# A decoder layer: the loop bodies of all five engines in another order

## What was changed

The calls in the bodies of SyncE, TensorE, ScalarE, VectorE and GpSimd stand in another order. Some calls name an earlier or later batch than before, which moves them by whole turns, some write to another of the three shared banks, and TensorE's depth is 6 where it was 5. In the parts of ScalarE and VectorE below, the lines taken out are left out; they are the same calls in the old order.

```diff
@@ -447,21 +447,21 @@
                 b, p = functools.partial(Batch, u), functools.partial(Pair, u)
                 if isinstance(u, int) and 2 <= u < 2 + N_EMPTY:
                     empty_slots(u - 2)
-                place_keys(b(-3))
-                write_queries(p(-1))
+                write_keys(p(-2))
+                place_queries(b(-4))
+                load_xN(b(-5))
+                place_keys(b(-4))
                 load_cT(b(-5))
                 if isinstance(u, int) and u in (18, 19):
                     load_expert(u - 18)
+                place_queries(b(-3))
                 load_xN(b(-4))
-                store(b(-10))
+                place_keys(b(-3))
+                load_cT(b(-4))
+                store(b(-12))
                 load_xT(p(0))
-                write_keys(p(-1))
-                load_xN(b(-3))
-                place_queries(b(-2))
-                load_cT(b(-4))
-                place_keys(b(-2))
-                place_queries(b(-1))
-                store(b(-9))
+                store(b(-11))
+                write_queries(p(-1))
             turns(sp, body, 6)
...
@@ -728,60 +728,60 @@
             def body(u):
                 b, p = functools.partial(Batch, u), functools.partial(Pair, u)
-                context_values(b(-7), M0, (e_qh, b(-7)))
-                turn(b(-5), 2)
-                scores(b(-4), 0)
-                scores(b(-4), 1)
-                cross_scores(b(-7), M1, (d_lg, b(-10)), (e_x1T, b(-7)))
-                context(b(-6), M0, (e_vh, b(-7)), (d_ql, p(-1)))
-                cross_out(b(-8), M2, (d_z1, b(-6)), (e_o, b(-8)))
-                latent(p(-1), M1, (d_B, b(-7)), (d_lat, p(-2)))
+                places(p(-6), M1, (e_qh, b(-7)), (e_x2T, b(-10)), (d_pose, p(-7)))
+                weigh_cross(b(-8), M2, (e_BT, b(-8)))
+                cross_scores(b(-7), M0, (d_z1, b(-6)), (e_vh, b(-7)))
+                context(b(-6), M2, (e_o, b(-8)), (d_ql, p(-1)))
+                cross_out(b(-8), M1, (d_pose, p(-6)), (e_qh, b(-7)))
+                logits(b(-10), M0, (d_B, b(-7)), (d_z2, b(-9)))
                 turn(b(-5), 3)
-                values(b(-3), M2, (d_z2, b(-8)), (d_z1, b(-6)), (e_v, b(-4)))
-                context_values(b(-6), M0, (e_kv, b(-6)))
+                turn_x2(b(-9), M2, (e_kv, b(-6)), (e_o, b(-8)), (e_x2T, b(-11)))
                 scores(b(-4), 2)
+                values(b(-3), M0, (d_lg, b(-10)), (d_B, b(-7)), (d_z1, b(-6)), (e_v, b(-4)))
+                latent(p(-1), M1, (d_z2, b(-8)), (d_lat, p(-2)))
                 scores(b(-4), 3)
-                turn(b(-4), 0)
-                turn_x2(b(-9), M1, (d_lat, p(-1)), (d_B, b(-7)), (d_lg, b(-10)))
-                keys(p(-1), M0, (e_vh, b(-6)), (d_ql, p(-1)))
                 weigh(b(-5), 0)
                 weigh(b(-5), 1)
                 weigh(b(-5), 2)
                 weigh(b(-5), 3)
-                turn_x1(b(-6), M0, (d_kl, p(-1)), (e_vh, b(-6)))
+                turn_cross(b(-7), M1, (d_lat, p(-1)), (d_z2, b(-8)))
+                keys(p(-1), M2, (e_x2T, b(-9)), (e_kv, b(-6)), (d_ql, p(-1)))
                 scores(b(-3), 0)
-                turn_cross(b(-7), M1, (e_x2T, b(-9)), (d_lat, p(-1)))
+                turn(b(-4), 0)
+                scores(b(-3), 1)
+                logits(b(-9), M0, (e_v, b(-3)), (d_lg, b(-10)))
+                weigh_cross(b(-7), M1, (e_BT, b(-7)))
                 turn(b(-4), 1)
-                logits(b(-9), M2, (e_v, b(-3)), (d_z2, b(-8)), (d_lg, b(-11)))
-                cross_query(b(-6), M0, (e_x1T, b(-6)))
-                scores(b(-3), 1)
+                turn_x1(b(-6), M0, (d_lg, b(-9)), (e_v, b(-3)))
                 turn(b(-4), 2)
-                weigh_cross(b(-7), M1, (e_BT, b(-7)))
-                cross_scores(b(-6), M2, (d_lg, b(-9)), (e_v, b(-3)))
-                out_proj(b(-5), M0, (e_qh, b(-6)))
-                context(b(-5), M1, (e_o, b(-7)), (d_lat, p(-1)))
+                out_proj(b(-5), M1, (e_o, b(-7)), (d_lat, p(-1)))
+                cross_query(b(-6), M2, (d_kl, p(-1)), (e_x2T, b(-9)))
+                cross_out(b(-7), M0, (e_x1T, b(-6)), (d_lg, b(-9)))
                 turn(b(-4), 3)
+                turn_x2(b(-8), M1, (d_z1, b(-5)), (e_o, b(-7)))
                 scores(b(-3), 2)
-                cross_out(b(-7), M0, (d_z1, b(-5)), (e_vh, b(-7)))
-                turn_cross(b(-6), M2, (d_B, b(-6)))
-                places(p(-5), M1, (e_kv, b(-5)), (e_o, b(-7)), (e_x2T, b(-9)))
-                scores(b(-3), 3)
+                context(b(-5), M2, (e_qh, b(-6)))
+                context_values(b(-6), M1, (e_x2T, b(-8)), (d_z1, b(-5)))
+                cross_scores(b(-6), M0, (d_z2, b(-7)), (e_x1T, b(-6)))
                 weigh(b(-4), 0)
                 weigh(b(-4), 1)
                 weigh(b(-4), 2)
                 weigh(b(-4), 3)
-                values(b(-2), M2, (e_BT, b(-6)), (e_v, b(-3)))
-                queries(p(0), M0, (d_z2, b(-7)), (d_z1, b(-5)), (d_kl, p(-1)))
+                values(b(-2), M0, (d_B, b(-6)), (e_v, b(-3)))
+                turn_x1(b(-5), M1, (e_vh, b(-6)))
+                queries(p(0), M2, (e_kv, b(-5)), (d_kl, p(-1)))
                 turn(b(-3), 0)
-                turn_x1(b(-5), M1, (d_pose, p(-5)), (e_kv, b(-5)))
-                weigh_cross(b(-6), M2, (e_v, b(-2)), (e_BT, b(-6)))
                 turn(b(-3), 1)
-                turn_x2(b(-8), M1, (e_x1T, b(-5)), (d_pose, p(-5)))
-                cross_query(b(-5), M0, (d_ql, p(0)), (d_z2, b(-7)))
-                out_proj(b(-4), M2, (e_o, b(-6)), (e_v, b(-2)))
-                logits(b(-8), M1, (e_x2T, b(-8)))
-
-            turns(pe, body, 5)
+                context_values(b(-5), M0, (e_v, b(-2)), (d_B, b(-6)))
+                scores(b(-3), 3)
+                cross_query(b(-5), M1, (e_x1T, b(-5)))
+                turn_cross(b(-6), M2, (d_ql, p(0)), (e_kv, b(-5)))
+                out_proj(b(-4), M0, (e_vh, b(-5)), (e_v, b(-2)))
+                turn(b(-3), 2)
+                scores(b(-2), 0)
+                scores(b(-2), 1)
+
+            turns(pe, body, 6)
             for s_, n in ((d_z1, B), (d_z2, B), (d_max, Q * B), (e_PT, Q * B), (d_aT, B), (d_pose, B // 2), (d_B, B), (d_lg, B), (e_o, B), (e_x2T, B)):
                 pe.wait_ge(s_, n)
...
@@ -998,50 +998,50 @@
             def body(u):
                 b, p = functools.partial(Batch, u), functools.partial(Pair, u)
+                put_context(b(-6), M2)
+                cross_exp(b(-7))
+                put_turned(b(-5), 3)
+                exponents(b(-4), 0)
+                normalise_first(b(-6))
+                exponents(b(-4), 1)
+                put_x2T(b(-9), M2)
+                exponents(b(-4), 2)
+                put_values(b(-3), M0)
+                put_turned_cross(b(-7), M1)
+                normalise_third(b(-10))
+                put_turned(b(-4), 0)
                 put_row(b(-10))
+                put_cross(b(-7), M1)
+                put_x1T(b(-6), M0)
                 put_turned(b(-4), 1)
...
                 exponents(b(-4), 3)
                 normalise_second(b(-8))
+                routing_exp(p(-5))
+                put_cross_query(b(-6), M2)
                 put_turned(b(-4), 2)
+                put_x2T(b(-8), M1)
+                put_turned(b(-4), 3)
+                normalise_first(b(-5))
+                put_context_values(b(-6), M1)
+                exponents(b(-3), 0)
+                put_context(b(-5), M2)
+                exponents(b(-3), 1)
+                put_values(b(-2), M0)
+                put_x1T(b(-5), M1)
+                put_queries(p(0), M2)
                 cross_exp(b(-6))
...
+                put_context_values(b(-5), M0)
                 put_turned(b(-3), 0)
                 exponents(b(-3), 2)
...
+                put_cross_query(b(-5), M1)
+                put_turned_cross(b(-6), M2)
+                normalise_third(b(-9))
+                put_turned(b(-3), 1)
+                put_row(b(-9))
+                put_cross(b(-6), M2)
+                normalise_second(b(-7))
                 exponents(b(-3), 3)
...
                 put_turned(b(-3), 2)
...
             turns(act, body, 5)
...
@@ -1322,62 +1322,62 @@
             def body(u):
                 b, p = functools.partial(Batch, u), functools.partial(Pair, u)
...
+                put_low_queries(p(0), M2)
                 choices(p(-5))
...
+                weighted(b(-4))
+                moments(3, b(-8))
                 maxima(b(-3), 3)
...
+                first_residual(b(-4), M0)
+                stats(1, b(-4))
+                put_places(p(-5), M1)
+                maxima(b(-2), 0)
+                positions(p(-5))
                 count(p(-5), 0)
...
                 overflow(p(-5))
                 slot_bases(p(-5))
+                cross_sums(b(-6))
+                put_slots(p(-5))
+                put_gates(p(-5))
+                moments(1, b(-4))
+                masked_scores(b(-5), M0)
                 put_tokens(p(-5))
...
```

(95 more changed lines are left out.)

## The computation

```python
# 1: self attention, 16 heads of 16
q = x @ W_q
latent = (x @ W_k + x @ W_v) @ W_down_kv
k_rec, v_rec = latent @ W_up_k, latent @ W_up_v
scores = einsum(q, k_rec) / sqrt(256) * decay
x = layernorm(x + (softmax(scores) @ v_rec) @ W_o)
# 2: cross attention, one head of 64, on a context of 361 rows
scores = (x @ Wq.T + bq) @ (ctx @ Wk.T + bk).T / 8, masked
x = layernorm(x + (softmax(scores) @ (ctx @ Wv.T + bv)) @ Wo.T + bo)
# 3: 16 experts, the best one for each token, 200 places in each expert
score = softmax(x @ Wg + bg); gate = max(score); idx = argmax(score)
h = relu(buf @ W1 + b1); y = h @ W2 + b2          # by expert
x = layernorm(x + y[idx, place] * gate)           # a token without a place keeps x
```

## Baseline

| | |
|---|---|
| time, median of 3 | 616.05 us |
| the profiled execution's own time | 616.01 us |
| its span in the profile | 614.2 us |
| TensorE busy | 560.1 us (91%) |
| VectorE busy | 457.8 us (75%) |
| ScalarE busy | 378.0 us (62%) |
| GpSimd busy | 328.4 us (53%) |
| mean granted TensorE clock | 0.953 |

### One profiled run, no edit

How to read it: one execution, slowest core, us unless ns; L and a number is a source line. 1 busy time by engine, 2 the same in 40 slices (tenths; PEclk the granted TensorE clock), 3 DMA queues, 4 the chain that set the end, 5 groups by cost and what they waited for, 6 DMA issues and landing times. The chain is left out here.

```text
span 614.2 us, 19913 instructions
## 1 busy us (share of the span) xinstructions
PE 560.1 (91%) x5736; PEld 506.0 (82%) x5736; DVE 457.8 (75%) x2111; ACT 378.0 (62%) x993; POOL 328.4 (53%) x560
## 2 busy tenths in 40 slices
PE   4589999999999999999999999519999999999992
PEld 3478888888888888888888787318999999999991
DVE  3267888988988988898898986414787687687782
ACT  1147778877887887887887887414635545545530
POOL 2134465766766765766676675430345535536534
PEclk9679999999999999999999999658999999999996
DMA  7865666656547547556555634522586877877820
GB/s 206 225 175 139 194 193 201 166 148 185 158 133 194 163 134 201 157 138 183 161 143 166 180 94 163 173 76 87 181 267 212 270 253 203 279 241 222 278 70 22
DMA packets 90392, 108.03 MB, mean 176 GB/s; under 512 B 14110, under 2 KB 78419, under 8 KB 90350
## 3 DMA queue, kind: packets, MB, share of 16 engines
q1 hardware_dynamic: 82832, 99.32, 55.2%
q0 software_dynamic: 4096, 5.81, 3.2%
q10 hardware_dynamic: 3422, 2.39, 1.5%
HBM read 81.97 MB, written 26.32 MB: 176 GB/s over the span
## 5 line engine op out<-in xcount | busy, mean ns | idle before, releaser
L1526 POOL TENSOR_TENSOR space<-space,mx 100x400 f32<-100x400 f32 x128 | 108.6, 855 | 86.3 <-DVE mx L1155 85.6
L1155 DVE CUSTOM_DVE_ANT_0 space<-bank,cst 100x100 f32<-100x100 f32 x512 | 102.2, 256 | 10.6 <-issue 5.6
L810 PE MATMUL bank<-bxT,w 128*128 128x200 f32 x512 | 92.0, 339 | 2.1 <-ACT bxT L845 2.1
L810 PEld LDWEIGHTS bank<-bxT,w 128*128 128x128 f32 x512 | 88.7, 194 | 2.6 <-ACT bxT L845 2.6
L832 PE MATMUL bank<-w2h,hh 128*100 128x256 f32 x256 | 72.8, 285 | 0.2 <-issue 0.2
L888 ACT ACTIVATE space<-space 100x400 f32<-100x400 f32 x128 | 68.6, 537 | 7.1 <-POOL space L1526 6.9
L832 PE MATMUL bank<-w2h,hl 128*100 128x256 f32 x256 | 71.8, 281 | 0.0
L832 PE MATMUL bank<-w2l,hh 128*100 128x256 f32 x256 | 71.8, 280 | 0.0
L845 ACT ACTIVATE pT<-bank 100x400 f32<-100x400 f32 x128 | 64.4, 504 | 6.0 <-PE bank L608 5.7
L594 PE MATMUL bank<-cst,space 100*100 100x100 f32 x512 | 65.7, 251 | 0.7 <-ACT space L888 0.7
L1509 POOL TENSOR_TENSOR rs<-ve,half 100x1 f32<-100x1 f32 x96 | 53.8, 561 | 11.6 <-ACT x L912 4.3
(11 more groups left out here) (148 smaller groups left out, 1496.4 us busy)
## 6 DMA issues: line engine op xcount, KB each, us to landing
w<-in_w SPq DMA_DIRECT2D x32, 1024.0 KB, 8.1
cT<-in_ctxT SPq DMA_DIRECT2D x32, 361.0 KB, 3.8
keys_d<-khl SPq DMA_DIRECT2D x64, 100.0 KB, 2.5
kM<-keys_d SPq DMA_DIRECT2D x64, 100.0 KB, 2.8
queries_d<-qhl SPq DMA_DIRECT2D x60, 100.0 KB
qS<-queries_d SPq DMA_DIRECT2D x30, 200.0 KB, 3.0
slots<-empty SPq DMA_DIRECT2D x5, 650.0 KB, 4.5
space<-slots SPq DMA_DIRECT2D x16, 203.1 KB
```

The lines of the kernel that those rows point to most:

```text
L810: i = mm(psH[q][:, (j % 2) * CAP:(j % 2 + 1) * CAP], w1[:, r, c, j * P:(j + 1) * P], bxT[:, r, c, :], start=c == 0, stop=c == DC - 1)
L1155: i = dve.tensor_tensor_reduce(sc[:, h, :], psS[g % 2][0:S, j * S:(j + 1) * S], dec, 1.0, -3.0e38, ALU.mult, ALU.max, mx[:, h:h + 1])
L1526: pool.tensor_tensor(quad, quad, mx[:, g * HQ:(g + 1) * HQ].rearrange("p (h o) -> p h o", o=1).broadcast_to([S, HQ, S]), ALU.subtract).the ...
```

## On the chip

New time over old: 1.0232, so slower.

The changed kernel takes 630.77 us (median of 4 runs, 629.94 to 632.62) where the kernel before takes 616.14 us (4 runs). The ratio is 1.0232, with a 95% interval of 1.0204 to 1.0260: slower by 2.3%, 14.6 us. The profiled execution took 629.94 us, its span is 628.1 us.

What follows compares the result with a forecast made beforehand. The prediction took TensorE to bound the first stage. Steady stretch 0, fill 0 and emptying 0 (error some 3 us) left the earlier 616 us: 616.0 us predicted, between 611.5 and 622.0.

Steps and rivals of the forecast that it cites:

- TensorE bounds the first stage: First stage, 120 to 200 and 280 to 360 us: TensorE is busy 79.99 and 79.43 of 80 us.
- The steady stretch adds 0: TensorE's steady stretch: the order changes no product, so it cannot shrink beyond a few tenths of a us; expected change 0.
- the emptying: Pipeline's end, 360 to 420 us, TensorE idle 21.1 us: expected change 0, with an error of some 3 us.
- TensorE's wait of 3.85 us: While the pipeline empties: TensorE's wait for oT, part of its 21.1 us idle there, expected to stay.
- VectorE's steps from places to slots: On VectorE: now close together, giving back about what a pair's places lose by coming about a third of a turn later.
- The strongest way to slower: weigh_cross and context share M2, 0.77 us apart: TensorE waits about 0.3 us in each of 16 turns, 5 us, giving 621.

## Review

### Why the prediction was wrong

The prediction was no change, 616 us within 611.5 to 622.0. The kernel took 630.8 us. The parts of it, one by one:

- *TensorE bounds the first stage, and an order can only lengthen the steady stretch.* Right. The turn went from 22.28 to 23.31 us, which is 10.3 us in ten turns.
- *The steady stretch adds 0.* This is the step that failed. It rested on the kernel before showing no waits there, and weighed only TensorE's own order. The main cause of the loss is a wait of ScalarE, in each steady turn, for the scatter that GpSimd issues from the buffer `row` to the experts' places in DRAM. In the new order GpSimd issues this scatter behind three subtractions, and ScalarE comes to overwrite `row` 2.64 us after that issue, where it came 3.37 us after it before. The scatter itself now takes 3.6 to 4.7 us to land, where it took 2.7 to 3.1 us. So ScalarE waits 1.0 to 2.2 us in each steady turn, the copy of oT (the cross attention's output) behind it is late, and TensorE's out_proj (the output projection of the self attention) waits 0.4 to 1.5 us for the bank that this copy empties: 7.3 us in ten turns. Shown by removal from either end: in the changed kernel, with ScalarE's row copy alone moved behind the copy of oT the kernel took 618.1 us, and with the scatter alone issued two subtractions earlier 623.8 us. Shown from the other side: in the kernel before, with its scatter alone issued one subtraction and one scale later, the time rose to 663.9 us. Of the 1.03 us that a turn had grown, 0.8 us went with the row copy moved.
- *No word on the landing time of a transfer.* The prediction took the transfers as they were. From the traces, the longer landing weighs more than the shorter distance. SyncE's new order puts its four query writes 0.3 us behind the scatter; in the one turn of the changed kernel in which they came 2.5 us ahead of it, the scatter landed in 2.8 us, ScalarE waited 0.29 us at the same distance of 2.64 us, and out_proj did not wait. No run moved SyncE's calls alone, so the cause of the longer landing is argued and not shown.
- *In the emptying, ScalarE's row copy (put_row) still stands ahead of the copy of oT, and TensorE's wait of 3.85 us stays.* I had seen this very wait at the end of the kernel before, took it for an affair of the end, and did not ask how far the same two instructions stood apart in a steady turn. The end itself went from 82.2 to 84.9 us; with the row copy moved behind the copy of oT it took 81.6 us. That part of the prediction held within the 3 us it allowed.
- *VectorE's steps from places to slots stand closer together and give back what the later places take.* Not measured by itself, and not what set the scatter's time in the steady turns. In one turn the slots were ready at 201.0 us and GpSimd reached the scatter at 205.5 us: its own order set the time of issue.
- *The strongest way to slower: the cross attention's products weigh_cross and context share bank M2 at a distance of 0.77 us, 0.3 us a turn, 621 us.* The direction was right, the place was not. The page's row for context in the changed kernel has no idle time before it (last column):

```profile
L640 PE MATMUL bank<-cT,xwkv 128*128 128x361 f32 x128 | 46.5, 486 | 0.0
```

The bank that hurt was M1, and its wait had come through two other engines.

What else stays open: with the row copy moved the kernel is still 0.3% over the one before (1.0015 to 1.0048). Its turn is 0.2 us longer, 22.50 against 22.28 us, with hardly a wait in TensorE's records. It may be the new neighbours of TensorE's products; that was not isolated. TensorE's new depth of 6 was not tried alone either.

### What to carry to other kernels

When bodies are reordered, list for every instruction that waits on a transfer what stands behind it on its engine, and measure the distance from the issue to that wait in one steady turn: here the time hung on 3.4 us against 2.6 us between a scatter and the reuse of its buffer, and on a landing of 2.8 us against 3.6 us and more. So list too what the other engines issue to the DMA engines right behind such a transfer: its landing time in the old order need not hold in the new one. A wait of a side job (the row copy) belongs behind the copies that free TensorE's banks, not ahead of them. An order that shows no wait may stand just short of one (0.6 us here, 3.4 less 2.8), so "no waits before" says nothing of the order after.

### What the runs showed of the hardware

A wait costs TensorE more than its length when the clock falls after it. With the scatter of the kernel before issued later, TensorE waited 2.3 us in each turn; in every other turn products behind that wait were slower (in one such turn 1.67 and 2.47 us in place of 1.03 and 1.38 us), and from 221.1 to 224.5 us, the stretch behind one such wait, the granted clock was 0.64 on average, which is the lower of its two levels (1.2 GHz) for most of it. In the changed kernel waits of 0.4 to 1.5 us left the clock at 1.00 over the steady turns, but after one of 2.67 us in the emptying out_proj took 2.00 us instead of 1.03 us, and the clock was 0.53 from 389.6 to 396.0 us.

The same scatter of 100 rows landed in 2.3 to 5.9 us within one execution. Its landing went with what SyncE issued around it. With the four query writes beginning within 0.4 us of the scatter, it landed in 3.6 to 4.7 us in the changed kernel, and in 3.5 to 5.8 us with the row copy moved. With the writes 2.2 us behind (scatter issued earlier, 133 to 315 us) it landed in 2.8 to 2.9 us, and with the writes about 4 us ahead (kernel before, 155 to 312 us) in 2.7 to 2.8 us. The busy share of the DMA engines alone does not tell it. From 205.5 to 209.6 us of the changed kernel, while the scatter shown was on its way, it was 0.73, and in the kernel before, from 200.2 to 203.6 us, 0.36; but with the scatter issued earlier it was 0.72 to 0.77 over the 3.4 us from each issue, and the landing was as short as before. "Trainium Kernel Development and Optimization" of the Trainium skill, section "Key Constraints", says that transfers issued by SyncE, ScalarE and GpSimd all run on the same 16 DMA engines and interleave. The later landing of GpSimd's scatter beside SyncE's writes (4.1 against 2.7 us) agrees with that, but no run here changed the traffic alone.
